# Text attention as small TensorE tiles: 32-row score tiles, 64-row projections, exponent after the transposes

### Which function is being tuned?

```python
h = e + (e + P)                                    # [64, 77, 192]
for _ in range(2):                                 # layers
    q, k, v = jnp.split(h, 3, axis=-1)             # 64 columns each
    Q = split_heads(relu(q @ Wq + bq))             # 12 heads of 16
    K = split_heads(relu(k @ Wk + bk))
    V = split_heads(relu(v @ Wv + bv))
    scores = jnp.einsum('bqhd,bkhd->bhqk', Q, K) * scale
    attn = softmax(scores, axis=-1)                # 77 x 77 for each head
    o = jnp.einsum('bhqk,bkhd->bqhd', attn, V).reshape(B, S, D)
    t = batchnorm(h + o, g1, b1)
    h = batchnorm(t + (t @ Wf + bf), g2, b2)
```

### What was edited?

The attention of the text encoder is rewritten. Each head's scores are a product over 32 rows (one of four row groups of the array), on the q and k where they lie, so the DMAs that spread q go. q and k are projected as two 64-row tiles side by side, both in the even turns, with their bias added by ScalarE; v for two samples in the odd turns, over 65 rows. VectorE takes the maxima of all twelve heads in one instruction and subtracts them in a second one; the lowered scores are transposed, and ScalarE takes the exponent of all twelve as it moves them out of PSUM. Twelve more matmuls with a constant of ones form the row sums; VectorE inverts them and multiplies the mixed result, and GpSimd adds it to the hidden state. The mix runs two turns behind the scores instead of one; the loop over the layers is unrolled. The clears of the padded q, of the staged input and of the probabilities go. The core of the diff, with most removed lines left out (they stand in the kernel above):

```diff
+        o_ps = ps_k[:, 0:2 * TXT]
+        d_ps = ps_k[:, 2 * TXT:4 * TXT]
...
+            def stage(b, par):
+                pool.tensor_copy(hqk[:, par, :], h[:, 0, cols(b, 2)])
+                pool.tensor_copy(hv[0:SLICE, par, :], h[0:D1, 1, cols(b, 2)]).then_inc(staged, 1)
...
+                if has(b, -2):
+                    pool.wait_ge(divided, n - 1)
+                    carry(pool, passed_pool)
+                    c = cols(b - 2)
+                    pool.tensor_tensor(h[:, 0, c], h[:, 0, c], o_sb[:, k % 2, 0, :], ALU.add)
+                    pool.tensor_tensor(h[0:D1, 1, c], h[0:D1, 1, c], o_sb[0:D1, k % 2, 1, :], ALU.add).then_inc(added, 1)
...
+            def q_relu(pair, par):
+                act.wait_ge(projected, pair + 1)
+                for c in range(3):
+                    a = act.activation(q_sb[:, par, c, :], ps_q[:, 2 * c * TXT:2 * (c + 1) * TXT], ACT.Relu,
+                                       bias=qk_bias[:, 0, c:c + 1], scale=float(D) ** -0.5)
+                a.then_inc(q_made, 1)
...
+            def v_relu(n, slot):
+                act.wait_ge(v_projected, n + 2)
+                for i in range(2):
+                    v4 = ps_q[0:TXT, i * D:(i + 1) * D].rearrange("p (g two d) -> p g two d", two=2, d=HD)
+                    to = v_sb[0:TXT, slot + i, :].rearrange("p (g q d) -> p g q d", q=4, d=HD)[:, :, 0:4:3, :]
+                    act.activation(to, v4, ACT.Relu).then_inc(v_made, 1)
+            def exp(n, par):
+                act.wait_ge(turned, n + 1)
+                act.activation(pt[:, par, :, :].rearrange("p (f g) t -> p f (g t)", f=2), ps_pt[0:TXT, :, 0:2 * SC],
+                               ACT.Exp).then_inc(exp_done, 1)
+            def turn(b, n, pair, k):
+                if k % 2 == 0 and has(b, 2):
+                    k_relu(pair + 1, 1 - k // 2)
...
+            def project(pair, par):
                 pe.wait_ge(staged, pair + 1)
                 for c in range(3):
...
+                    t = slice(2 * c * TXT, 2 * (c + 1) * TXT)
+                    pe.matmul(ps_q[:, t], wqk[0:SLICE, c, :], hqk[0:SLICE, par, :], start=True, stop=True)
+                    mm = pe.matmul(ps_k[:, t], wqk[SLICE:128, c, :], hqk[SLICE:128, par, :], start=True, stop=True)
                 mm.then_inc(projected, 1)
...
+            def project_v(par):
+                for i in range(2):
+                    pe.matmul(ps_q[0:TXT, i * D:(i + 1) * D], hv[0:SLICE + 1, par, i * TXT:(i + 1) * TXT], wv[0:SLICE + 1, :],
+                              start=True, stop=True).then_inc(v_projected, 1)
+            def scores(k):
+                t = slice((k % 2) * TXT, (k % 2 + 1) * TXT)
                 for c in range(3):
...
+                    for r in range(4):
+                        g = slice(32 * r, 32 * r + 32)
+                        mm = pe.matmul(ps_s[0:TXT, r, c * TXT:(c + 1) * TXT], q_sb[g, k // 2, c, t], k_sb[g, k // 2, c, t],
+                                       start=True, stop=True)
                 mm.then_inc(scored, 1)
...
+            def turn_scores(par):
+                for c in range(3):
+                    for r in range(4):
+                        head = 4 * c + r
+                        mm = pe.transpose(ps_pt[0:TXT, head // 6, (head % 6) * TXT:(head % 6 + 1) * TXT], lowered[:, par, r, c, :],
+                                          ident[0:TXT, 0:TXT])
+                mm.then_inc(turned, 1)
+            def mix(k):
+                par = k % 2
+                for i in range(2):
+                    for g in range(4):
+                        at = slice(32 * g, 32 * g + 32)
+                        pe.matmul(o_ps[at, 0:TXT], v_sb[0:TXT, k, 32 * (2 * g + i):32 * (2 * g + i) + 32], pt[:, par, 2 * g + i, :],
+                                  start=(i == 0), stop=(i == 1))
+                for i in range(2):
+                    for g in range(4):
+                        at = slice(32 * g, 32 * g + 32)
+                        pe.matmul(d_ps[at, 0:TXT], one_cols[0:TXT, i, :], pt[:, par, 2 * g + i, :], start=(i == 0), stop=(i == 1))
+                for i in range(2):
+                    for g in (4, 5):
+                        at = slice(32 * (g - 2), 32 * (g - 2) + 32)
+                        pe.matmul(o_ps[at, TXT:2 * TXT], v_sb[0:TXT, k, 32 * (2 * g + i):32 * (2 * g + i) + 32], pt[:, par, 2 * g + i, :],
+                                  start=(i == 0), stop=(i == 1))
+                for i in range(2):
+                    for g in (4, 5):
+                        at = slice(32 * (g - 4), 32 * (g - 4) + 32)
+                        mm = pe.matmul(d_ps[at, TXT:2 * TXT], one_cols[0:TXT, i, :], pt[:, par, 2 * g + i, :], start=(i == 0), stop=(i == 1))
                 mm.then_inc(mixed, 1)
...
+            def turn(b, n, pair, k):
+                if has(b, 0):
+                    if k % 2 == 0:
+                        pe.wait_ge(q_made, pair + 1)
+                        pe.wait_ge(k_made, pair + 1)
+                    if has(b, -1):
+                        pe.wait_ge(lower_done, n)
+                    scores(k)
+                if k % 2 == 0 and has(b, 2):
+                    pe.wait_ge(v_made, 2 * pair + 2)
+                    if has(b, -3):
+                        pe.wait_ge(divided, n - 2)
+                    project(pair + 1, 1 - k // 2)
+                if has(b, -1):
+                    if not has(b, 0):
+                        pe.wait_ge(lower_done, n)
+                    if has(b, -2):
+                        pe.wait_ge(exp_done, n - 1)
+                    turn_scores((k + 1) % 2)
+                if has(b, -2):
+                    pe.wait_ge(exp_done, n - 1)
+                    if has(b, -3):
+                        pe.wait_ge(divided, n - 2)
+                    if k % 2 == 0 and has(b, 2):
+                        pe.wait_ge(k_made, pair + 2)
+                    mix((k + 2) % 4)
+                if k % 2 == 1 and has(b, 1):
+                    pe.wait_ge(q_made, pair + 2)
+                    project_v(1 - k // 2)
...
+            wide = [TXT, 4, 3, TXT]
+            def lower(n, par):
+                s = ps_s[0:TXT, :, 0:SC].rearrange("p r (c t) -> p r c t", c=3)
+                dve.wait_ge(scored, n + 1)
+                dve.tensor_reduce(out=top[:, par, :, :], in_=s, axis=AX.X, op=ALU.max).then_inc(topped, 1)
+                dve.wait_ge(topped, n + 1)
+                dve.tensor_tensor(lowered[:, par, :, :, :], s, top[:, par, :, :].unsqueeze(3).to_broadcast(wide),
+                                  ALU.subtract).then_inc(lower_done, 1)
+            def divide(n, par, used):
                 dve.wait_ge(mixed, n + 1)
...
+                dve.reciprocal(inv[:, 0:TXT], d_ps[:, 0:TXT])
+                dve.reciprocal(inv[D1:128, TXT:2 * TXT], d_ps[0:D1, TXT:2 * TXT]).then_inc(inverted, 1)
+                dve.wait_ge(inverted, n + 1)
+                if used is not None:
+                    dve.wait_ge(added, used)
+                dve.tensor_tensor(o_sb[:, par, 0, :], o_ps[:, 0:TXT], inv[:, 0:TXT], ALU.mult)
+                dve.tensor_tensor(o_sb[0:D1, par, 1, :], o_ps[D1:128, TXT:2 * TXT], inv[D1:128, TXT:2 * TXT],
+                                  ALU.mult).then_inc(divided, 1)
+            def measure(b, n):
+                dve.wait_ge(added, n + 1)
                 dve.bn_stats(out=stats[:, 0, ds(b, 1), :], in_=h[:, 0, cols(b)])
                 dve.bn_stats(out=stats[0:D1, 1, ds(b, 1), :], in_=h[0:D1, 1, cols(b)]).then_inc(z_ready, 1)
+            def turn(b, n, pair, k):
+                if has(b, 0):
+                    lower(n, k % 2)
+                if has(b, -2):
+                    divide(n - 2, k % 2, n - 3 if has(b, -4) else None)
+                if has(b, -3):
+                    measure(b - 3, n - 3)
```

More of the change, by code:

```diff
@@ L110, in text_phase @@
         pos = S.sb("pos", [128, 2, TXT])
-        wqk = S.sb("wqk", [128, 2, 3, 128])
+        wqk = S.sb("wqk", [128, 3, 128])
+        qk_bias = S.sb("qk_bias", [128, 2, 3])
         wv = S.sb("wv", [128, D])
@@ L114, in text_phase @@
         vecs = S.sb("vecs", [128, 5, 2])
-        hs = S.sb("hs", [128, 2, 3, 2 * TXT])
-        q_all = S.sb("q_all", [128, 3, 2 * TXT])
-        q_sb = S.sb("q", [128, 4, 2, 3, 2 * TXT])
+        hqk = S.sb("hqk", [128, 2, 2 * TXT])
+        hv = S.sb("hv", [128, 2, 2 * TXT])
+        q_sb = S.sb("q", [128, 2, 3, 2 * TXT])
         k_sb = S.sb("k", [128, 2, 3, 2 * TXT])
         v_sb = S.sb("v", [128, 4, 2 * D])
[L122 to L126, removed]
+        one_cols = S.sb("one_cols", [128, 2, 32])
+        top = S.sb("top", [TXT, 2, 4, 3])
+        lowered = S.sb("lowered", [TXT, 2, 4, 3, TXT])
+        pt = S.sb("pt", [TXT, 2, TH, TXT])
+        inv = S.sb("inv", [128, 2 * TXT])
+        o_sb = S.sb("o", [128, 2, 2, TXT])
         stats = S.sb("stats", [128, 2, BATCH, 6])
@@ L138, in text_phase @@
         ps_pt = S.ps("probsT", [128, 2, 512])
[L139 to L142, removed]
+        ps_q = S.ps("q_bank", [128, 512])
```

(177 more changed lines are left out.)

42 lines of the change are left out of this document (11 added, 31 removed).

### What did one profiled run look like?

One profiled execution on the slowest core, in us unless ns is written; L12 is line 12 of the kernel. 1 busy time (PEld: TensorE's weight loads), 2 busy tenths in 40 slices (PEclk: granted clock), 3 DMA queues, 4 the chain that ended last, 5 costly groups with the idle time before them and its releaser, 6 DMA issues. The chain is left out here.

```text
span 3564.3 us, 87874 instructions
## 1 busy us (share of the span) xinstructions
PE 3139.1 (88%) x26998; PEld 2804.0 (79%) x26999; DVE 2007.0 (56%) x7390; ACT 1138.9 (32%) x4758; POOL 1544.7 (43%) x2012
## 2 busy tenths in 40 slices
PE   2699978999879999999999999999993889999998
PEld 1588858888458888888888888888883788888887
DVE  2577766777537666666666666666674222222222
ACT  0477757777322222222222222222220111111111
POOL 5444414444014454454444444445453334343343
PEclk9999999999779999999999999999996999999999
DMA  1100000000021111111111111111113555555553
GB/s 41 27 22 21 21 7 22 21 22 21 0 64 43 44 57 43 51 48 42 56 43 42 56 42 47 52 43 56 43 44 128 171 160 167 174 169 176 169 170 118
DMA packets 134690, 244.48 MB, mean 69 GB/s; under 512 B 48895, under 2 KB 96155, under 8 KB 134264
## 3 DMA queue, kind: packets, MB, share of 16 engines
q1 hardware_dynamic: 108168, 198.02, 18.4%
q0 software_dynamic: 26352, 44.60, 4.2%
HBM read 176.06 MB, written 56.06 MB: 65 GB/s over the span
## 5 line engine op out<-in xcount | busy, mean ns | idle before, releaser
L286 ACT ACTIVATE t_probs<-t_scores,t_top 77x77 f32<-77x77 f32 x1536 | 468.7, 318 | 141.6 <-DVE t_top L476 141.6
L253 POOL TENSOR_TENSOR t_probs<-t_probs,t_rinv 77x231 f32<-77x231 f32 x512 | 276.0, 568 | 350.1 <-DVE t_rinv L486 350.1
L754 POOL TENSOR_SCALAR f_ob<-f_rt 99x192 f32<-99x192 f32 x192 | 146.2, 770 | 474.2 <-DVE f_rt L1131 474.1
L1262 POOL DMA_INDIRECT out<-m_ob,m_ids x153 | 158.5, 1036 | 431.7 <-DVE m_ob L1420 427.0
L1343 PE MATMUL m_y<-m_wo,m_hidT 128*128 x1836 | 323.9, 326 | 0.7 <-DVE m_ob L1420 0.7
L286 ACT ACTIVATION_READ_ACCUMULATOR t_probs<-t_scores,t_top 77x1 f32 x1536 | 308.0, 201 | 0.0
L829 PE MATMUL f_bank<-f_w_tok,f_patches 128*99 128x192 f32 x1536 | 290.0, 333 | 20.1 <-DMA f_patches<-in_patches 20.1
L1326 PE MATMUL m_u<-m_xa,m_wi 128*128 128x128 f32 x1836 | 240.5, 282 | 65.2 <-DMA m_wi<-in_wi 64.0
L1343 PEld LDWEIGHTS m_y<-m_wo,m_hidT 128*128 128x128 f32 x1836 | 294.8, 190 | 1.1 <-issue 1.0
L1326 PEld LDWEIGHTS m_u<-m_xa,m_wi 128*128 128x128 f32 x1836 | 223.5, 194 | 88.8 <-issue 79.2
L1290 ACT ACTIVATE m_hidT<-m_u 128x384 f32<-128x384 f32 x153 | 75.0, 490 | 679.2 <-PE m_u L1332 679.2
(11 more groups left out here) (211 smaller groups left out, 6790.6 us busy)
## 6 DMA issues: line engine op xcount, KB each, us to landing
m_wi<-in_wi SPq DMA_DIRECT2D x153, 576.0 KB, 3.8
f_patches<-in_patches SPq DMA_DIRECT2D x64, 594.0 KB, 4.4
t_q<-t_q_all SPq DMA_DIRECT2D x256, 57.8 KB, 2.0
token_rows<-f_rt SPq DMA_DIRECT2D x64, 150.0 KB
token_rows<-f_rt SPq DMA_DIRECT2D x64, 148.5 KB
m_wo<-in_wo SPq DMA_DIRECT2D x1, 9216.0 KB, 25.1
token_rows<-f_rt SPq DMA_DIRECT2D x64, 116.7 KB
out<-f_ob SPq DMA_DIRECT2D x64, 74.2 KB
```

The source lines that it names most:

```text
L253: pool.tensor_tensor(probs[0:TXT, p4 % 2, r, :, :], probs[0:TXT, p4 % 2, r, :, :], rinv[:, p4 % 2, r, :].unsqueeze(2).to_broadcast([TXT, 3 ...
L286: e = act.activation(probs[0:TXT, par, r, c, :], ps_s[0:TXT, r, c * TXT:(c + 1) * TXT], ACT.Exp, bias=top[:, r, c:c + 1], accum_out=rsum[: ...
L1262: pool.indirect_dma_start(out=out.rearrange("b t n -> (b t) n"), out_offset=bass.IndirectOffsetOnAxis(ap=idt[:, p:p + 1], axis=0), in_=ob[ ...
```

### What were the times without the change?

| what | value |
| --- | --- |
| median of three runs | 3565.43 us |
| the profiled execution: its time / its span | 3566.18 us / 3564.3 us |
| TensorE (PE) matmul busy | 3139.1 us, 88% |
| VectorE (DVE) busy | 2007.0 us, 56% |
| ScalarE (ACT) busy | 1138.9 us, 32% |
| GpSimd (POOL) busy | 1544.7 us, 43% |
| 267 to 500 us: PE / DVE / ACT / POOL busy, of 233 us | 210.34 / 168.18 / 171.28 / 99.66 us |
| granted TensorE clock in that stretch | 0.98 |

### Faster or slower?

Slower: a run takes 4.6% more time than it did.

The changed kernel took 3730.23 us, the median of four runs (3725.15 to 3744.2). Against the kernel before, run beside it (3567.24 us), the ratio is 1.0458, with a 95% interval of 1.0438 to 1.0477: 163 us slower, where 110 us faster was forecast.

A forecast was written before the change was run, and what follows sets the result against it. TensorE was taken to pace the text attention, VectorE next. Turns falling from 5.60 to 4.75 us save 109 us, fewer clears 6, less about 5 for fill and drain: 3455 us, range 3385 to 3530.

The forecast's parts named there:

- A turn takes 4.75 us.: Text attention, one run of score products to the next: from 5.60 us to 4.75, saving 109 us over 128 turns.
- The small tiles overlap: TensorE's text attention: scores as four row tiles side by side fall from 81 to 35 ns a record, 0.85 us.
- The rival, that small tiles don't overlap: TensorE's text attention: scores stay 1.95 us, mix 2.5, turn 6.4 us, kernel 3670 us; chance of any slowdown 0.07.
- VectorE at 3.6 us of work, 3.9 with waits: VectorE's attention turn, the next bound: maxima and subtraction 1.11 us each, six 77-element operations 0.22 us each.
- a danger: VectorE's text attention: a reciprocal slower per element than a copy would push VectorE to the front, eating part of the gain.
- The stages behind the text encoder stay as they are: Fusion and experts after the text stage: the forecast sum contained no term for any change there.
- Fewer clears at the start, 6 us: Start of the program: fewer clears give some 6 us, of which longer pipeline fill and drain takes about 5 back.

### Why was the prediction wrong?

The changed kernel is 163 us slower than the kernel before, and 275 us slower than forecast (3730 against 3455 us), for two reasons of like size. First, TensorE ran its new attention at half clock, 1.2 GHz for most of the time (0.55 of 2.4 GHz in layer 2, where the kernel before had 0.98). This cost 127 us: with the score products made three times over and nothing else changed, the clock was 0.98 and 0.97 and the two layers took 668 us instead of 795. Second, the change moved the loops of two untouched stages to other places in the instruction streams, and TensorE and VectorE then stood each time that such a loop began a new pass: 105 us. With TensorE's layer loop rolled again the experts fell from 871 to 818 us; with 89 one-element memsets added to VectorE's stream as well the fusion fell from 1779 to 1729 us. With all three edits the kernel took 3500 us (ratio 0.980 to the kernel before). That this lies in the range forecast confirms little, since the extra scores are part of it. Point by point:

- **"A turn takes 4.75 us."** This step failed. It priced TensorE's records at the clock that the old, full stream had, 1.00 in its stretches, and never asked if the lighter stream would keep it. A turn took 6.2 us, as 12.3 us for two. Where the clock held, with the tripled scores, it took 4.95 us, as 9.9 us for two, against 5.6 us before. The few unaltered turns that ran wholly at full clock took 4.72 to 4.82 us, the forecast's figure, but by luck: in the first of them TensorE's own work was 3.5 us, where 4.6 was forecast with waits of 0.46 us in it, and waits for VectorE of 0.48 and 0.75 us filled the rest. A third, of 1.15 us, came right behind, the matmuls covered 4.08 of 6.00 us, and the clock fell. The Trainium skill, "TensorE: Matmul & The Clock Gate", on the clock gate in Part 1, states that the throttled state is the default and that activity releases it; that work added to TensorE made the attention 127 us shorter agrees.
- **The small tiles overlap.** Right, and better than forecast: at full clock 24 records of scores take 0.58 us from their start to the start of the next operation, 24 ns a record, and 72 of them 1.41 us, 20 ns a record; 35 ns was forecast, from no row. The mix with the row sums was mis-sized most: forecast at 37 ns a record, 1.8 us a turn, it took 0.98 us for its 48 records (183.05 to 184.03 us), 20 ns each. The rival, that small tiles don't overlap, gave 3670 us, nearer the measured time, but for a reason that did not occur.
- **VectorE at 3.6 us of work, 3.9 with waits.** Mis-sized by the reciprocals. The maxima and the subtraction took 1.12 us each, as worked out. But a reciprocal of 77 columns took 0.64 us where a copy took 0.24; the two made VectorE's turn 0.8 us longer, and it needed 4.45 us, so that it set the pace at full clock, ahead of TensorE's 3.5 us. The prediction named this as a danger and left it unpriced. With copies in their place one layer fell from 398 to 317 us, the other only from 397 to 372, with a granted clock of 0.82 in the one and 0.59 in the other.
- **The stages behind the text encoder stay as they are.** The sum put them at nothing, without a reason. This failed as well, for 105 us. The unrolled layer loop lengthened TensorE's stream ahead of them; VectorE's became shorter, by 89 instructions. The kernel before with its TensorE layer loop unrolled, and nothing else changed, lost 32 us in the experts in its profiled execution and 18 us by the medians (ratio 1.0051).
- **Fewer clears at the start, 6 us.** In size right: the first layer starts 7.2 us earlier. No run put the clears back alone.

What stays open is which property of TensorE's activity keeps the clock. Waits alone don't tell: with the copies in place of the reciprocals, matmuls covered 26.7 of 30.0 us at full clock and it fell nonetheless; with tripled scores they covered 53.7 of 60.0 us and it held. The share of the transposes in TensorE's work, 0.98 of the 3.5 us of a full-clock turn, was not varied by itself either. The plain scores at a full clock that holds were not run, so that what the change is worth without the extra work is not known.

The Trainium skill, "Runtime: NRT & Kernel Launch", on instruction fetch mechanics, gives the second cause a mechanism: each engine holds instructions in a small buffer filled in blocks of 16 KiB (128 KiB for TensorE, 32 KiB for most others), and a branch to a block that isn't there waits for its transfer. The runs agree: TensorE stood at the experts' loop six times, as often as the loop jumps back in its seven passes, with 0.89 MB more of instructions moved in that stage, some 148 KB for each jump, and shifting VectorE's loop by 89 instructions removed its wait. The same section says that kernels prefer full unrolling where they can; here the kernel took 3669 us with TensorE's layer loop rolled and 3730 us with it unrolled, since unrolling shifted the loops that follow. A pause also costs clock: behind VectorE's wait in the fusion TensorE was busy for 1.29 of 5 us, and the granted clock of the next 5 us was 0.56.

### What carries over to other kernels?

When a change makes TensorE's work lighter, price its turn at both clocks, and look at what it will wait for at full clock: if another engine becomes the pace, the clock may go and take the whole gain with it. The first look at the new profile should be at the granted clock by stage. After any change compare the stages that it does not touch: an equal stage that got longer, with waits in each pass of a loop that the profile gives no releaser for, points to the loop's place in the instruction stream, which a few instructions without effect or a rolled loop can move. Price an operation by rows of its own kind and width, since a row of three columns says nothing of its cost per column.

### What was unexpected of the hardware?

- A kernel can get faster when TensorE is given more to do: with 6,144 more records it was 133 us faster (3597 against 3730 us).
- At half clock the new attention covers TensorE's time fully by the records, and the clock does not come back for long. Here from 580 to 680 us of the changed kernel:

```profile
580.00:680.00 100.00, 100.00 (x1486) 84.34 (x1484) 69.20 (x127) 34.26 (x83) 13.96 (x48) 0.50 0.00 1
```

- The granted clock reads 1.00 in the changed kernel until 180 us, but in the attention, up to 179 us, the matmuls last as long as at half clock: scores 1.08 us at 163 us and at 404 us, 0.65 us at full clock.

```profile
163.47 1.08 PE L349 MATMUL t_scores<-t_k,t_q 32*77 32x77 f32 x24
```

  The column overstates the clock of layer 1 (0.64 against 0.55 in layer 2, at the same length); the length of like matmuls is the surer sign.
- A reciprocal costs 641 ns for 77 columns and 154 ns for 3, so 6.6 ns a column (487 ns over 74 columns), where a copy or a maximum costs 1.05.
